# Probability tiles of two attentions turned by DMA and VectorE instead of TensorE, values products as native fp32

**Trace summary.** How to read it: one execution, slowest core, us unless ns; L and a number is a source line. 1 busy time by engine, 2 the same in 40 slices (tenths; PEclk the granted TensorE clock), 3 DMA queues, 4 the chain that set the end, 5 groups by cost and what they waited for, 6 DMA issues and landing times.

```text
span 1661.1 us, 30511 instructions
## 1 busy us (share of the span) xinstructions
PE 1562.7 (94%) x9968; PEld 1386.3 (83%) x9976; DVE 1013.4 (61%) x2152; ACT 802.7 (48%) x1805; POOL 836.7 (50%) x998
## 2 busy tenths in 40 slices
PE   6799698899999999999988999999999999999978
PEld 5556497799898998989878889989898989899875
DVE  6775886665656666566664555565656565555664
ACT  3565363554554545445442554444445454545451
POOL 4477262755554565545353644636364554445350
PEclk8899999999999999999999999999999999999998
DMA  3100253110120101101020010101010010101010
GB/s 145 45 1 1 86 175 107 35 49 26 44 57 6 57 25 44 38 25 44 7 102 20 26 39 20 46 13 51 6 38 25 19 38 25 38 19 32 8 42 26
DMA packets 28437, 68.61 MB, mean 41 GB/s; under 512 B 4402, under 2 KB 4786, under 8 KB 27858
## 3 DMA queue, kind: packets, MB, share of 16 engines
q1 hardware_dynamic: 28370, 67.76, 12.9%
HBM read 66.69 MB, written 1.05 MB: 41 GB/s over the span
## 4 chain that ended last, share of the span: by engine, by line
PE 83%; DVE 10%; ACT 2%; issue 2%; POOL 2%; DMA 0%; DVEq 0%; another core or an unknown queue 0%; POOLq 0%; ACTq 0%
PE bank L719 22%; PE bank L721 21%; PE bank L720 21%; PE bank L861 9%; PE bank L1734 3%; PE bank L1761 2%; PE bank L801 2%; POOL P L1375 1%; DVE PTl L1052 1%; PE bank L1623 1%; PE bank L1688 1%; DVE negm L1031 1%; PE bank L1670 1%; DVE KTl L1002 1%; PE bank L1685 1%
## 5 line engine op out<-in xcount | busy, mean ns | idle before, releaser
L1162 POOL TENSOR_SCALAR PR<-PR,lrec 128x768 f32<-128x768 f32 x256 | 236.1, 923 | 516.2 <-DVE lrec L1044 514.4
L940 ACT ACTIVATE PTh<-bank 128x512 fp32r<-128x512 f32 (+1 forms) x512 | 223.5, 489 | 356.7 <-PE bank L861 356.5
L1052 DVE TENSOR_TENSOR PTl<-bank,PTh 128x512 fp32r<-128x512 f32 (+1 forms) x512 | 259.3, 548 | 5.7 <-ACT PTh L940 2.4
L719 PE MATMUL bank<-PTh,Vh 128*128 128x256 f32 x768 | 229.6, 299 | 16.4 <-DVE PTl L1052 7.9
L861 PE MATMUL bank<-ident,PR 128*128 128x128 f32 x1536 | 210.2, 273 | 11.6 <-DVE PTl L1052 11.6
L721 PE MATMUL bank<-PTh,Vl 128*128 128x256 f32 x768 | 218.9, 285 | 0.0
L720 PE MATMUL bank<-PTl,Vh 128*128 128x256 f32 x768 | 218.7, 285 | 0.0
L861 PEld LDWEIGHTS bank<-ident,PR 128*128 128x128 f32 x1536 | 173.2, 140 | 16.6 <-issue 7.9
L719 PE MATMUL bank<-KTh,qTh 128*128 128x512 f32 (+1 forms) x512 | 178.2, 348 | 1.9 <-DVE KTl L1002 1.4
L720 PE MATMUL bank<-KTl,qTh 128*128 128x512 f32 (+1 forms) x512 | 174.0, 340 | 0.0
L721 PE MATMUL bank<-KTh,qTl 128*128 128x512 f32 (+1 forms) x512 | 172.9, 338 | 0.0
(11 more groups left out here) (259 smaller groups left out, 3860.7 us busy)
## 6 DMA issues: line engine op xcount, KB each, us to landing
WQraw<-in_wq SPq DMA_DIRECT2D x64, 256.0 KB, 2.6
WOraw<-in_wo SPq DMA_DIRECT2D x64, 256.0 KB, 2.7
WKVraw<-in_wkv SPq DMA_DIRECT2D x16, 512.0 KB, 4.1
GUraw<-in_gu SPq DMA_DIRECT2D x8, 896.0 KB, 4.9
WDraw<-in_wd SPq DMA_DIRECT2D x7, 512.0 KB, 3.3
C2raw<-in_ctx SPq DMA_DIRECT2D x1, 2048.0 KB, 10.5
Ksel<-in_kc SPq DMA_DIRECT2D x16, 128.0 KB, 2.4
Vsel<-in_vc SPq DMA_DIRECT2D x16, 128.0 KB, 2.5
```

Of the source, the lines that this page charges most:

```text
L719: pe.matmul(out, lh, rh, start=start and i == 0, stop=False)
L940: act.activation(PTh[:, p % 2, lo:hi, (t % 2) * P:(t % 2 + 1) * P], TP[half][:, 0:(hi - lo) * P].rearrange("p (k n) -> p k n", n=P), ACT.C ...
L1052: v.tensor_tensor(PTl[:, p % 2, lo:hi, c], TP[half][:, 0:(hi - lo) * P].rearrange("p (k n) -> p k n", n=P), PTh[:, p % 2, lo:hi, c].bitcas ...
L1162: pool.tensor_scalar(PR[:, t % 4, :], PR[:, t % 4, :], lrec[:, t % 4:t % 4 + 1], 1.0, ALU.mult, ALU.mult).then_inc(s.pn, 1)
```

**Timings so far.**

- time, median of 3 (lowest to highest): 1663.08 us (1661.65 to 1666.12)
- span of the profiled execution: 1661.1 us
- TensorE busy: 1562.7 us (94%)
- VectorE, ScalarE, GpSimd busy: 61%, 48%, 50%
- DMA: 68.61 MB, mean 41 GB/s
- share of TensorE in the chain of work that ended last: 83%
- 128 steps of stage 4, from 305.7 us to 851.6 us: 545.9 us, TensorE busy 539.49
- 128 steps of stage 5, from 911 us to 1603 us: 692 us, TensorE busy 675.38

**Computes.**

```python
# stage 4, _L1_attn_ref
scores = jnp.einsum('bhld,bhtd->bhlt', qh, k_full) / math.sqrt(HD)
attn = jax.nn.softmax(scores, axis=-1)
out = jnp.einsum('bhlt,bhtd->bhld', attn, v_full)
out = out.transpose(0, 2, 1, 3).reshape(b, l, NH * HD)
return out @ wo.T
...
# stage 5, _L1_xattn_ref (q and k with an rms norm ahead of it)
scores = jnp.einsum('bhgqd,bhkd->bhgqk', qg, k) * scale
probs = jax.nn.softmax(scores.astype(jnp.float32), axis=-1).astype(q.dtype)
out = jnp.einsum('bhgqk,bhkd->bhgqd', probs, v)
...
return out @ Wo
```

**Modification.** The transposes on TensorE, the copies out of PSUM and the splitting of the turned tiles and of the values go. A scaled tile now goes out to DRAM by a DMA of SyncE's queue, which lays it out by blocks of 32 queries, and comes back by a DMA of ScalarE's queue with 32 blocks of keys on the partitions; VectorE then transposes 32x32 squares of it into `PT`, in fp32. The values product is one native fp32 matmul for each block. The two PSUM banks of the transposes go to the items of the plan: two for values products, two for all others. The lag grows from 3 to 5 steps, some items and weight loads move to other steps, and each issue of SyncE waits with an instruction of its own. Each of the two moves carries 128x768 fp32 (384 KB) for each of 256 tiles; the pieces are of 192 values (768 bytes) on the way out and 3,072 bytes on the way in.

```diff
-LAG = 3
+LAG = 5
+VSTEP = 6
+WO_STEPS = (4, 6, 8, 8)
...
     for t in range(NT):
-        late[LAG + 1].append(("wo", t, -1))
+        late[WO_STEPS[t]].append(("wo", t, -1))
...
+        moved = nc.dram_tensor("moved", (8, 4, P, KEYS // 4), F32, kind="Internal").ap()
...
-        TP = [PS[4], PS[5]]
-        MS = [PS[6], PS[7]]
+        MS = PS[4:8]
...
                 elif what == "pv":
                     h, b = i // 2, i % 2
-                    pe.wait_ge(s.v_lo, G + 1)
-                    pe.wait_ge(s.t_lo, 2 * NQT * G + 4 * i + 4)
+                    pe.wait_ge(s.v_copied, G + 1)
+                    pe.wait_ge(s.m_turned, NQT * G + 2 * i + 2)
                     bank_free(kind, u, g)
                     base = KT6 * b if A.n_tiles > KT6 else 0
-                    three(pe, m[:, 0:2 * P],
-                          [(Vh[:, base + k, :], Vl[:, base + k, :], PTh[:, i % 2, k, :],
-                            PTl[:, i % 2, k, :]) for k in range(KT6)]).then_inc(s.pv_done, 1)
+                    for k in range(KT6):
+                        ins = pe.matmul(m[:, 0:2 * P], V[:, base + k, :], PT[:, i % 2, k, :],
+                                        start=(k == 0), stop=(k == KT6 - 1))
+                    ins.then_inc(s.pv_done, 1)
...
-            def turn(g, t):
...
-                    for j in blocks:
-                        ins = pe.transpose(TP[half][:, (j - blocks[0]) * P:(j - blocks[0] + 1) * P],
-                                           PR[:, t % 4, j * P:(j + 1) * P], ident[:, :])
...
             def exps(g, t):
...
-                wait(act, s.t_done, 2 * n - 6)
                 src = SC[t % 2][:, :, :].rearrange("p b n -> p (b n)")[:, 0:KEYS]
+                dst = PR[:, t % 4, :]
+                wait(act, s.m_out[t % 2], 16 * (8 * g + t // 2 - 1))
+                src = src.rearrange("p (k b i) -> p k b i", b=4, i=32)
+                dst = dst.rearrange("p (b k i) -> p k b i", b=4, i=32)
...
+            def move_in(g, t):
+                act.wait_ge(s.m_out[t % 2], 16 * (8 * g + t // 2 + 1))
+                wait(act, s.m_turned, NQT * g + t - 3)
+                act.dma_start(PD[:, t % 4, :], moved[t % 8].rearrange("b (j c) x -> (b j) (c x)", c=4))\
+                    .then_inc(s.m_in[t % 4], 16)
...
                 for t in range(NQT):
+                    if t >= 2 and present(kind, 0):
+                        move_in(g, t - 2)
+                    if t < 2 and present(kind, -1):
+                        move_in(g - 1, NQT + t - 2)
...
-            def turned_lo(g, t):
-                n = NQT * g + t
+            def turned(g, t):
                 p = t // 2
...
+                v.wait_ge(s.m_in[t % 4], 16 * (4 * g + t // 4 + 1))
+                if t % 2 == 0:
+                    wait(v, s.pv_done, 8 * g + p - 1)
+                dst = PT[:, p % 2, :, (t % 2) * P:(t % 2 + 1) * P]
+                v.transpose(dst.rearrange("p k (j c) -> p c k j", c=4),
+                            PD[:, t % 4, :].rearrange("p (c k i) -> p c k i", c=4, i=32))\
+                    .then_inc(s.m_turned, 1)
...
                 for t in range(NQT):
-                    if own:
-                        maxes(g, t)
+                    lagged(kind, turned, g, t)
...
+                    if own:
+                        maxes(g, t)
...
+            def move_out(g, t):
+                sp_wait(sp, s.pn, NQT * g + t + 1)
+                sp.dma_start(moved[t % 8].rearrange("b q x -> q b x"),
+                             PR[:, t % 4, :].rearrange("q (b x) -> q b x", b=4))\
+                    .then_inc(s.m_out[t % 2], 16)
...
+                for t in range(NQT):
+                    move_out(g, t)
+                    if t == 4 and more:
+                        load_wq(sp, A, g + 1, 0)
```

More of the change, by code:

```diff
@@ L72, in bank @@
     def bank(self, kind, u):
-        return self.uses(kind).index(u) % 2
+        mine = [w for w in self.uses(kind) if (w[0] == "pv") == (u[0] == "pv")]
+        return mine.index(u) % 2 + (0 if u[0] == "pv" else 2)
 class AttentionSems:
@@ L84, in __init__ @@
         self.pn = sem("a_pn")
-        self.t_done = sem("a_t_done")
-        self.t_hi = sem("a_t_hi")
-        self.t_lo = sem("a_t_lo")
+        self.m_out = [sem("a_m_out0"), sem("a_m_out1")]
+        self.m_in = [sem(f"a_m_in{i}") for i in range(4)]
+        self.m_turned = sem("a_m_turned")
         self.pv_done = sem("a_pv_done")
@@ L96, in __init__ @@
         self.k_sc = sem("a_k_sc")
-        self.v_hi = sem("a_v_hi")
-        self.v_lo = sem("a_v_lo")
+        self.v_copied = sem("a_v_copied")
         self.wkv_raw = sem("a_wkv_raw")
@@ L160, in attention_plan @@
         order += early[s] + late[s]
-    assert len(order) % 2 == 0
+    assert sum(u[0] == "pv" for u in order) % 2 == sum(u[0] != "pv" for u in order) % 2 == 0
     return Plan(early, late, order, n_kv // len(kv_steps))
@@ L339, in build @@
         assert r.end >= IQ_END
-        WKVraw = r("WKVraw", [P, KC * 2 * HD])
         WKVh = r("WKVh", [P, KC, 2 * HD], F32R)
+        WKVraw = at("WKVraw", [P, KC * 2 * HD], F32, r.end)
         WKVl = r("WKVl", [P, KC, 2 * HD], F32R)
@@ L350, in build @@
         KVraw = r("KVraw", [P, 12, 2 * HD])
-        Vh = r("Vh", [P, 12, HD], F32R)
-        Vl = r("Vl", [P, 12, HD], F32R)
+        V = r("V", [P, 12, HD])
         WOraw = r("WOraw", [P, 2, D])
@@ L359, in build @@
         PR = r("PR", [P, 4, KEYS])
-        PTh = r("PTh", [P, 2, KT6, 2 * P], F32R)
-        PTl = r("PTl", [P, 2, KT6, 2 * P], F32R)
+        PD = r("PD", [P, 4, KEYS])
+        PT = r("PT", [P, 2, KT6, 2 * P])
         assert r.end <= top, r.end
@@ L484, in build @@
         pool_waits = sem("pool_waits")
+        sp_waits = sem("sp_waits")
         ld_f = sem("ld_f")
@@ L492, in build @@
         gt_done = sem("gt_done")
-        g_ev = sem("g_ev")
-        g_mx = sem("g_mx")
         g_ex = sem("g_ex")
-        g_s = sem("g_s")
+        gates = sem("gates")
         z_done = sem("z_done")
@@ L522, in context_hi @@
                 act.wait_ge(ld_ctxT, 16)
-                act.wait_ge(A4.s.v_lo, NKV)
+                act.wait_ge(A4.s.v_copied, NKV)
                 act.wait_ge(A4.s.q_lo, REP * NKV)
@@ L543, in context_pool @@
             pool.wait_ge(ld_ctxT, 16)
-            pool.wait_ge(A4.s.v_lo, NKV)
+            pool.wait_ge(A4.s.v_copied, NKV)
             pool.wait_ge(A4.s.q_lo, REP * NKV)
@@ L589, in build @@
         A4 = attention(0, False, OwnSems(sem, "a4", False), a["wq1"], a["wkv1"], a["wo1"],
-                       2, 6, 2, [8, 12], XTh, XTl, cols4, wk4)
+                       2, 6, 2, [11, 12], XTh, XTl, cols4, wk4)
         A5 = attention(NKV, True, OwnSems(sem, "a5", True), a["wq2"], a["wkv2"], a["wo2"],
-                       12, 12, 4, [6, 8, 9, 10, 12, 13], XCh, XCl, cols5, wk5)
+                       12, 12, 4, [7, 9, 10, 11, 12, 13], XCh, XCl, cols5, wk5)
         LN1, LNQ, LNF, LN4, LN5, LN6 = range(6)
@@ L767, in bank_free @@
             def bank_free(kind, u, g):
-                parity = plan.bank(kind, u)
+                mine = plan.bank(kind, u)
                 before = plan.uses(kind)[:plan.uses(kind).index(u)]
@@ L772, in bank_free @@
                 while True:
-                    same = [w for w in before if plan.bank(k, w) == parity and present(k, w[2])]
+                    same = [w for w in before if plan.bank(k, w) == mine and present(k, w[2])]
                     if same:
@@ L852, in scores @@
                 ins.then_inc(s.s_done, 1)
-            def turn(g, t):
-                n = NQT * g + t
-                pe.wait_ge(s.pn, n + 1)
-                for half, blocks in enumerate((range(0, 4), range(4, KT6))):
-                    wait(pe, s.t_lo, 2 * n - 1 + half)
-                    for j in blocks:
-                        ins = pe.transpose(TP[half][:, (j - blocks[0]) * P:(j - blocks[0] + 1) * P],
-                                           PR[:, t % 4, j * P:(j + 1) * P], ident[:, :])
-                    ins.then_inc(s.t_done, 1)
             def body(kind, g):
@@ L898, in item @@
                     if i == 0:
-                        wait(act, s.v_lo, G)
+                        wait(act, s.v_copied, G)
                         wait(act, o.ktr_done, A.n_ktr * (G - A.g0))
@@ L928, in exps @@
                 else:
-                    act.activation(PR[:, t % 4, :], src, ACT.Exp, bias=negm[:, t % 4:t % 4 + 1],
+                    act.activation(dst, src, ACT.Exp, bias=negm[:, t % 4:t % 4 + 1],
                                    accum_out=lsum[:, t % 4:t % 4 + 1]).then_inc(s.exp_done, 1)
[L932 to L942, removed]
+            def move_in(g, t):
[3 more added lines that the diff above has]
+                    .then_inc(s.m_in[t % 4], 16)
             def body(kind, g):
@@ L946, in body @@
                 for t in range(NQT):
+                    if t >= 2 and present(kind, 0):
+                        move_in(g, t - 2)
+                    if t < 2 and present(kind, -1):
```

(99 more changed lines are left out.)

6 lines of the change are left out of this document (3 added, 3 removed).

**Outcome.** The edit cost 7.3% of the run time.

The changed kernel takes 1783.3 us (median of 4, 1782.9 to 1785.0) where the kernel before took 1663.9 us in the same comparison: a ratio of 1.073, with an interval of 1.071 to 1.075. It is 7.3% slower. The profiled execution has a span of 1781.7 us, 120.6 us more than before.

The account below looks back on a forecast made before the run. TensorE was taken to bound both attentions, with about 120 us less work after the change. Limited by the way through DRAM, stage 5 gains about 50 us, stage 4 about 30, drains cost some 10: 1593 us, between 1548 and 1680.

Parts of the forecast that it names:

- TensorE's work falls by 120 us: Both attentions: TensorE is left with about 120 us less work, in steps of 3.8 and 4.9 us.
- Its two terms: TensorE in both attentions: six transposes fewer per tile save 180 us over 256 tiles; native values products add 59 us.
- VectorE exchanges two subtractions for one transpose of about 1 us, and neither VectorE nor ScalarE becomes the limit: Attention tiles: VectorE swaps two subtractions for a transpose of about 1 us, ScalarE loses its copies; neither limits.
- The way through DRAM: Both attentions: exponential to outward move takes 7 to 9 us, against two steps of 7.6 (stage 4) and 9.9 (stage 5).
- Stage 5 gains 50 us, stage 4 gains 30: The two attentions: stage 5 gets about 50 us shorter, stage 4 about 30.
- The longer drain behind each stage costs some 10 us: Behind stages 4 and 5: the longer drain costs some 10 us.
- The rival: full DMA engines, 1880 us: Attentions' DMA: 768-byte packets at 0.12 us fill the engines, way out 990 us, back 320; about 1880 us; slower: chance 0.25.

**Why the prediction was wrong.**

Forecast were 1593 us and a faster kernel; measured were 1783 us, 7.3% slower. The main cause: TensorE, which has less to do, is made to wait by the order of VectorE's program. The transpose of an earlier tile, 1.56 us, stands ahead of the reciprocal and the maximum of the present one; so the maximum starts 1.91 us behind its scores in stage 4 and 2.25 in stage 5, where it was 0.13 and 0.35, the exponential comes later in each step, and what ScalarE does behind it (the copies of queries and outputs that TensorE waits for) later still. With nothing changed but the transpose behind the maximum, the kernel took 1679.0 us: 104 of the 119 us of loss. With the transpose cut to half its blocks, in its old place (half of the probabilities are then left out), it took 1710.6 us. The second cause is four weight loads, 1.28 MB, that SyncE issues just ahead of the first outward move of each key head, which then lands after 7.0 us, and ScalarE waits for it in order. With these loads issued later alone the kernel took 1735.1 us; with both edits 1629.8 us, 1.8% faster than the kernel before.

Point by point:

- **TensorE's work falls by 120 us.** Right in the sum, and partly by luck: the work of both attentions, counted at full clock, fell by 112 us (538.7 and 673.5 us to 485.1 and 615.4). Its two terms were both too large. Six transposes took 0.57 us from the first start to the next product (median, from the records), 146 us for 256 tiles where 180 were said: 1.47 us for twelve was the length of records that overlap. The values product of two tiles went from 2.23 to 2.40 us, 22 us more where 59 were said. The two make 124 us; what brings it to 112 was not followed.
- **VectorE exchanges two subtractions for one transpose of about 1 us, and neither VectorE nor ScalarE becomes the limit.** This step failed: it put at nothing what the transpose holds up behind it on VectorE, and that measured 104 us. The size was off (1.56 us), and the reasoning more so: VectorE is busy for only 60% of the span and never the limit by its sum, but the change puts the transpose ahead of the maximum, where the kernel before had its subtractions behind. What counted was the distance from a score to its exponential, not the busy share: ScalarE's waits for maxima were 583.5 us, and 370.0 us with the transpose moved behind the maximum. In the Trainium skill, "Vector Engine (DVE) Microarchitecture Reference", section "3.8 The reshape front-end and per-opcode configuration", the transpose mode is said to sustain one element per cycle per lane. The traces have 1.56 us for 768 and 0.86 us for 384 fp32 elements of a lane, 1.8 ns for each further one, where the maximum over 768 takes 0.94 us in all: they do not bear that rate out for this transpose if the maximum takes an element a cycle, and the measurement decides.
- **The way through DRAM may hold the two-step loop (from a tile's exponential to the landing of its outward move): 7 to 9 us against 7.6 and 9.9.** Right in size, partly by luck: it took 8.1 us in stage 4 and 8.9 in stage 5 on average (from the records). The outward move usually lands in 2.9 us, less than the 4 us supposed, while 2.3 and 3.2 us pass between an exponential and its reciprocal, a wait that the sum put at nothing. ScalarE waited 198.8 us for outward moves. Of these 93.6 us were for the first move of a key head, late because of the loads issued just ahead of it, which the prediction left out; the other 105 us were mostly for moves that landed in under 5 us, where the loop itself was too long, as feared. With the return moves issued by SyncE, so that ScalarE waits for none of these landings, the kernel took 1712.1 us. The Trainium skill says in "DMA: Bandwidth & Descriptors", section "Queues, rings and completion order", that on each DMA engine descriptors are consumed in ring order. No run here shows that this order is what delays the first move: it landed after 7.0 us behind the loads and 3.1 us with the loads issued later, but return moves on ScalarE's own queue, issued among the same loads, also took 6.4 us and 3.5, while the DMA engines were busy for 0.96 of the time in the stretch looked at.
- **Stage 5 gains 50 us, stage 4 gains 30.** Both came out the other way: stage 5 went from 692.3 to 731.4 us, stage 4 from 546.1 to 615.5. TensorE's idle time was priced only as far as the two-step loop might hold back some of the gain. 143 us more of it came, and with it a lower clock: 160 us of TensorE's busy time ran at half clock, 1.2 GHz, against 6 us before, worth 77 us. So the pauses cost about half their length again.
- **The longer drain behind each stage costs some 10 us.** About right: 5 us between the attentions and 7 us behind the last (59.2 to 64.3 and 57.8 to 65.0).
- **The rival: full DMA engines, 1880 us.** It named the right side for a wrong reason. The way back was priced well, 18.7% of 1781.7 us or 333 us of all 16 engines where 320 were said. The queue of weights and outward moves takes 28.9% of the engines' time where the weights alone took 12.9%, so the way out costs about 301 us (0.289 x 1781.7 - 0.129 x 1661.1), not 990: a 768-byte packet takes about 0.04 us, a third of what was assumed. Over the attentions they were busy for 0.62 and 0.52 of the time, though for 0.89 on average while the first move of a key head was under way, among the loads (from the records). And with the transpose behind the maximum and the loads issued later the same bytes moved in 154 us less.

What stays open: with both edits, the transpose behind the maximum and the loads later, 71 us of TensorE's idle time are left, some 28 of them in waits of values products for the transpose, and some 37 us are missing to the 1593 us forecast. Another place for the transpose, or moves spread otherwise, was not tried. The change also puts the reciprocal, which needs the exponential of the step before, ahead of the maximum; no run put it back. Nor does a run tell the order on SyncE's queue from DMA engines that are full for a while.

**What to carry to other kernels.**

When work moves to an engine that is far from full, ask what it stands ahead of in that engine's program: 1.56 us on a VectorE busy for 60% cost 104 us, because the maximum, the exponential and the copies behind it all came later. When a transfer has to land in time, list what is issued just ahead of it, on its queue or on another, and what waits for its landing in order. And price each pause of a dense TensorE above its length: here 143 us more of idle time came with 154 us more of work at half clock, which cost another 77.

**What the runs showed of the hardware.**

VectorE's transpose of 32x32 squares in fp32 takes 1557 ns for 128x768, 1.7 times the 940 ns of the maximum over as many elements. A native fp32 product of 256 columns takes 0.40 us of TensorE at full clock, just over three times an fp32r product (0.12 us), so that one native product in place of three of fp32r is nearly even (2.4 us against 2.2 for the product of two tiles). Packets of 768 bytes on the way to DRAM were much cheaper for the DMA engines than their count made one fear: 0.038 us each on average, against 0.16 us for those of 3,072 bytes on the way back and a mean of 0.12 us for those of 2.4 KB before. A move of 384 KB lands in about 3 us, but in 7.0 us behind 1.28 MB of loads issued on the same queue in the 2.6 us before it, and in 6.4 us when it is issued among them on another queue.
